# A decoder layer on 8 cores: last step of two norms on ScalarE, another order of loads, strips filled later

### Which function is being tuned?

```python
x = layernorm(x + self_attention(x))        # latent keys/values (GELU), causal softmax, output projection
x = layernorm(x + cross_attention(x, ctx))  # 375 keys, ALiBi bias, softmax, output projection
x = layernorm(x + moe(x))                   # router softmax, best 2 of 8 experts of 256x256
# layernorm(y) = (y - mean(y)) / sqrt(var(y) + 1e-5)
```

### What was edited?

`layernorm` of the first two norms leaves VectorE. GpSimd now also makes `below` = -mean * rstd, and ScalarE computes Identity(y * rstd + below). The third norm stays as it was. The second pair's `xT` is loaded from SyncE's list rather than ScalarE's; in that list the `slopes` stand ahead of all bias tables (`alibi`), `steps` behind the weights for keys and values, the two `after` waits are gone, and the rest is reordered. ScalarE fills `k_strips` (`strips_filled`, 0) behind the first four exps rather than first of all. TensorE's list, the others' lists and the table of PSUM banks are new throughout (cut here).

```diff
@@ -298,6 +299,9 @@
 
             def load_x(b):
                 sp.dma_start(x_in[b][:], x[b]).then_inc(x_loaded[b], 16)
+
+            def load_xT(p):
+                sp.dma_start(xT[p][:], x_turned[p]).then_inc(xT_loaded[p], 16)
 
             def load_queries():
                 const("queries", wq[:], w_queries)
@@ -361,13 +365,12 @@
                 sp.dma_start(out[b], y3[:]).then_inc(stored, 16)
 
             for step, *at in (
-                (load_causal,), (load_columns,), (load_queries,), (load_steps,), (load_x, 0), (load_keys,), (load_kv,),
-                (load_ctx, 0), (after, "xT"), (load_bias_rows,), (load_cross,), (load_x, 1), (load_alibi, 0),
-                (load_ctx, 1), (spread_keys, 0), (load_outs,), (load_alibi, 1), (load_near,), (load_ctx, 2),
-                (load_slopes,), (load_alibi, 2), (load_x, 2), (spread_keys, 1), (load_x, 3), (load_alibi, 3),
-                (after, "keys"), (load_ctx, 3), (spread_keys, 2), (stage_weights, 0), (stage_weights, 1),
-                (stage_weights, 2), (spread_keys, 3), (stage_weights, 3), (store, 0), (store, 1), (store, 2),
-                (store, 3),
+                (load_columns,), (load_causal,), (load_queries,), (load_keys,), (load_xT, 1), (load_ctx, 0),
+                (load_kv,), (load_steps,), (load_ctx, 1), (load_x, 0), (load_slopes,), (load_x, 1), (load_bias_rows,),
+                (load_outs,), (load_x, 2), (load_alibi, 0), (load_x, 3), (spread_keys, 0), (load_cross,),
+                (load_alibi, 1), (load_near,), (load_ctx, 2), (load_alibi, 2), (spread_keys, 1), (load_alibi, 3),
+                (stage_weights, 0), (load_ctx, 3), (spread_keys, 2), (stage_weights, 1), (stage_weights, 2),
...
@@ -678,8 +681,6 @@
             act.dma_start(xT[0][:], x_turned[0]).then_inc(xT_loaded[0], 16)
             act.wait_ge(s["minus_set"], 1)
             nc.scalar.activation(table_value[:], minus_one[:], ACT.Gelu)
-            awaited(act, "columns")
-            act.dma_start(xT[1][:], x_turned[1]).then_inc(xT_loaded[1], 16)
 
             def weights(k):
 
...
+            def layernorm(n, dst, y, b):
+
+                act.wait_ge(s[f"below{n}"], b + 1)
+                return nc.scalar.activation(dst[:], y[:], ACT.Identity, bias=below[n - 1][:, 0:1],
+                                            scale=rstd[n - 1][:, 0:1])
+
+            def norm_self(b):
+                since(act, s["x1T_mm"], b)
+                since(act, s["x1b_sb"], b)
+                layernorm(1, x1, y1, b).then_inc(s["x1_sb"], 1)
+
+            def norm_cross(b):
+                since(act, s["x2T_mm"], b)
+                since(act, s["moe_acc"], (b - 2) * EXPERTS + 1)
+                layernorm(2, x2[b % 2], y2, b).then_inc(s["x2_sb"], 1)
 
...
-                (strips_filled, 0), (latent, 0), (keys_self, 0), (values_self, 0), (latent, 1), (exps_self, 0, 0),
-                (keys_cross, 0, 0), (keys_cross, 0, 1), (exps_self, 0, 1), (exps_self, 0, 2), (exps_self, 0, 3),
-                (values_cross, 0, 0), (take_self, 0, 2), (keys_self, 1), (exps_self, 1, 0), (take_self, 0, 3),
-                (values_self, 1), (exps_self, 1, 1), (exps_self, 1, 2), (out_self, 0), (exps_self, 1, 3),
-                (take_self, 1, 1), (exps_self, 2, 0), (values_cross, 0, 1), (keys_cross, 1, 0), (take_self, 1, 2),
-                (att_self_turned, 0), (strips_filled, 1), (out_self, 1), (exps_self, 2, 1), (values_cross, 0, 2),
-                (take_self, 2, 0), (keys_cross, 1, 1), (exps_self, 2, 2), (x1_turned, 0), (exps_self, 2, 3),
-                (att_self_turned, 1), (take_self, 2, 2), (take_self, 2, 3), (exps_self, 3, 0), (values_self, 2),
...
+                (latent, 0), (keys_self, 0), (values_self, 0), (latent, 1), (exps_self, 0, 0), (keys_cross, 0, 0),
+                (exps_self, 0, 1), (exps_self, 0, 2), (exps_self, 0, 3), (keys_cross, 0, 1), (strips_filled, 0),
+                (exps_self, 1, 0), (take_self, 0, 2), (take_self, 0, 3), (values_cross, 0, 0), (exps_self, 1, 1),
+                (values_cross, 0, 1), (values_cross, 0, 2), (exps_self, 1, 2), (out_self, 0), (keys_self, 1),
+                (take_self, 1, 1), (exps_self, 1, 3), (take_self, 1, 2), (values_self, 1), (att_self_turned, 0),
+                (exps_self, 2, 0), (exps_self, 2, 1), (keys_cross, 1, 0), (values_cross, 1, 0), (strips_filled, 1),
+                (take_self, 2, 0), (out_self, 1), (norm_self, 0), (exps_self, 2, 2), (exps_self, 2, 3),
+                (keys_cross, 1, 1), (x1_turned, 0), (take_self, 2, 2), (att_self_turned, 1), (take_self, 2, 3),
+                (values_self, 2), (exps_self, 3, 0), (values_cross, 1, 1), (out_self, 2), (exps_self, 3, 1),
+                (keys_cross, 2, 0), (norm_self, 1), (exps_self, 3, 2), (keys_cross, 2, 1), (values_cross, 1, 2),
...
@@ -920,11 +939,6 @@
                 nc.vector.tensor_scalar(veps[n - 1][:], mv[n - 1][:, 1:2], EPS, None, ALU.add)\
                     .then_inc(s[f"veps{n}"], 1)
 
-            def layernorm(n, dst, y, b):
-                dve.wait_ge(s[f"rstd{n}"], b + 1)
-                return nc.vector.tensor_scalar(dst[:], y[:], mv[n - 1][:, 0:1], rstd[n - 1][:, 0:1],
-                                               ALU.subtract, ALU.mult)
-
             def att_self(b):
                 normalised("s", b, rsum_s, att_s)
 
...
             def norm_experts(b):
-                layernorm(3, y3, y3, b).then_inc(s["out_sb"], 1)
+                dve.wait_ge(s["rstd3"], b + 1)
+                nc.vector.tensor_scalar(y3[:], y3[:], mv[2][:, 0:1], rstd[2][:, 0:1], ALU.subtract, ALU.mult)\
+                    .then_inc(s["out_sb"], 1)
...
-                (take_self, 0, 0), (max_self, 1, 0), (max_self, 1, 1), (take_self, 0, 1), (max_self, 1, 2),
-                (max_self, 1, 3), (queries_self, 1), (max_self, 2, 0), (max_self, 2, 1), (take_self, 1, 0),
-                (att_self, 0), (take_self, 1, 3), (max_self, 2, 2), (max_self, 2, 3), (residual_self, 0),
-                (norm_self, 0), (take_self, 2, 1), (att_self, 1), (max_self, 3, 0), (max_self, 3, 1),
-                (queries_cross, 0), (max_self, 3, 2), (max_self, 3, 3), (residual_self, 1), (max_cross, 0, 0, 0),
-                (max_cross, 0, 0, 1), (max_cross, 0, 0, 2), (norm_self, 1), (take_self, 3, 0), (max_cross, 0, 0, 3),
-                (max_cross, 0, 1, 0), (att_self, 2), (max_cross, 0, 1, 1), (max_cross, 0, 1, 2), (max_cross, 0, 1, 3),
-                (max_cross, 0, 2, 0), (max_cross, 0, 2, 1), (queries_strips, 0, 0), (max_cross, 0, 2, 2),
...
+                (queries_self, 1), (take_self, 0, 0), (max_self, 1, 0), (max_self, 1, 1), (max_self, 1, 2),
+                (take_self, 0, 1), (max_self, 1, 3), (take_self, 1, 0), (att_self, 0), (max_self, 2, 0),
+                (max_self, 2, 1), (max_self, 2, 2), (max_self, 2, 3), (take_self, 1, 3), (residual_self, 0),
+                (take_self, 2, 1), (max_self, 3, 0), (max_self, 3, 1), (att_self, 1), (max_self, 3, 2),
+                (queries_cross, 0), (max_self, 3, 3), (residual_self, 1), (take_self, 3, 0), (max_cross, 0, 0, 0),
+                (max_cross, 0, 0, 1), (max_cross, 0, 0, 2), (max_cross, 0, 0, 3), (max_cross, 0, 1, 0),
+                (max_cross, 0, 1, 1), (max_cross, 0, 1, 2), (max_cross, 0, 1, 3), (queries_strips, 0, 0),
+                (queries_strips, 0, 1), (att_self, 2), (max_cross, 0, 2, 0), (max_cross, 0, 2, 1),
...
@@ -1137,11 +1143,19 @@
                 nc.gpsimd.tensor_tensor(rstd[n - 1][:], veps[n - 1][:], minus_half[:], ALU.pow)\
                     .then_inc(s[f"rstd{n}"], 1)
 
+            def mean_below(n, b):
+
+                pool.wait_ge(s[f"rstd{n}"], b + 1)
+                nc.gpsimd.tensor_scalar(below[n - 1][:], mv[n - 1][:, 0:1], rstd[n - 1][:, 0:1], -1.0, ALU.mult,
+                                        ALU.mult).then_inc(s[f"below{n}"], 1)
+
             def norm_self(b):
                 inverse_deviation(1, b)
+                mean_below(1, b)
 
             def norm_cross(b):
                 inverse_deviation(2, b)
+                mean_below(2, b)
 
             def norm_experts(b):
                 inverse_deviation(3, b)
...
             for step, *at in (
-                (lower_self, 0, 0), (lower_self, 0, 1), (lower_self, 0, 2), (lower_self, 0, 3), (bias_x, 0),
-                (lower_self, 1, 0), (lower_self, 1, 1), (keys_parts, 0, 0), (lower_self, 1, 2), (lower_self, 1, 3),
-                (lower_self, 2, 0), (keys_parts, 0, 1), (keys_parts, 1, 0), (lower_self, 2, 1), (lower_self, 2, 2),
-                (norm_self, 0), (lower_self, 2, 3), (bias_x1, 0), (keys_parts, 1, 1), (lower_self, 3, 0), (bias_x, 1),
...
+                (lower_self, 0, 0), (lower_self, 0, 1), (lower_self, 0, 2), (lower_self, 0, 3), (keys_parts, 0, 0),
+                (bias_x, 0), (lower_self, 1, 0), (lower_self, 1, 1), (lower_self, 1, 2), (lower_self, 1, 3),
+                (bias_x, 1), (keys_parts, 0, 1), (bias_x, 2), (lower_self, 2, 0), (lower_self, 2, 1),
```

(129 more changed lines are left out.)

99 lines of the change are left out of this document (11 added, 88 removed), and 70 rows, old and new, of the table BANKS.

### What did one profiled run look like?

One profiled execution on the slowest core, in us unless ns is written; L12 is line 12 of the kernel. 1 busy time (PEld: TensorE's weight loads), 2 busy tenths in 40 slices (PEclk: granted clock), 3 DMA queues, 4 the chain that ended last, 5 costly groups with the idle time before them and its releaser, 6 DMA issues. The chain is left out here.

```text
span 170.0 us, 4608 instructions; the slowest of 8 cores (159.2 to 170.0 us)
## 1 busy us (share of the span) xinstructions
PE 141.1 (83%) x1658; PEld 104.2 (61%) x1658; DVE 117.0 (69%) x452; ACT 72.6 (43%) x182; POOL 82.5 (49%) x111
## 2 busy tenths in 40 slices
PE   6556999999991998989999969089995699999930
PEld 2335679877861666778767757067674476777720
DVE  1030359676964688777595697956699868999892
ACT  3061475789512145843777547313344233400100
POOL 8300187788807019791439988900318335123221
PEclk9967599999999599999999999957999789999997
DMA  7898923569986000013602531000000000000000
GB/s 126 92 273 203 264 72 71 144 180 188 204 206 190 5 4 2 4 31 69 245 2 56 138 105 47 0 4 0 4 2 0 4 0 4 27 0 27 2 27 27
DMA packets 6051, 12.95 MB, mean 76 GB/s; under 512 B 1143, under 2 KB 3687, under 8 KB 6030
## 3 DMA queue, kind: packets, MB, share of 16 engines
q1 hardware_dynamic: 5742, 12.21, 31.0%
q10 hardware_dynamic: 288, 0.46, 0.8%
HBM read 10.67 MB, written 0.46 MB: 65 GB/s over the span
## 5 line engine op out<-in xcount | busy, mean ns | idle before, releaser
L957 DVE CUSTOM_DVE_ANT_0 lowered_x<-bank,alibi_sb 112x375 f32<-112x375 f32 x64 | 32.0, 543 | 11.0 <-PE bank L551 8.2
L788 ACT ACTIVATE probsT_x<-bank 128x336 f32<-128x336 f32 x64 | 23.8, 455 | 14.1 <-PE bank L573 13.9
L1181 POOL TENSOR_TENSOR probsT_x<-probsT_x,near_sb 119x448 f32<-119x448 f32 x16 | 18.2, 1137 | 14.2 <-ACT probsT_x L788 14.2
L1154 POOL TENSOR_TENSOR probs_s<-probs_s,nmax_s 112x448 f32<-112x448 f32 x16 | 14.7, 937 | 18.1 <-DVE nmax_s L890 18.1
L1137 POOL TENSOR_TENSOR rstd<-veps,minus_half 112x1 f32<-112x1 f32 x12 | 6.6, 551 | 26.8 <-DVE veps L920 26.8
L890 DVE CUSTOM_DVE_ANT_0 probs_s<-bank,causal_sb 112x112 f32<-112x112 f32 x64 | 13.0, 270 | 9.3 <-PE bank L467 9.3
L573 PE MATMUL bank<-q_strips,k_strips 32*128 32x112 f32 x384 | 15.4, 291 | 0.8 <-DMA k_strips<-k_x 0.3
L573 PEld LDWEIGHTS bank<-q_strips,k_strips 32*128 32x128 f32 x384 | 12.8, 191 | 4.7 <-issue 3.2
L925 DVE TENSOR_SCALAR x<-y,mv,rstd 112x256 f32<-112x256 f32 x8 | 11.4, 1428 | 3.9 <-POOL rstd L1137 3.7
L404 PE MATMUL bank<-xwkv,ctxT 128*128 128x256 f32 (+1 forms) x48 | 13.7, 410 | 0.3 <-DVE lows L957 0.3
L404 PE MATMUL bank<-ctxT,xwkv 128*128 128x375 f32 x32 | 13.6, 559 | 0.0
(11 more groups left out here) (123 smaller groups left out, 309.2 us busy)
## 6 DMA issues: line engine op xcount, KB each, us to landing
alibi_sb<-in_alibi_dram SPq DMA_DIRECT2D x4, 656.2 KB, 11.1
w_stage<-in_w_staged_dram SPq DMA_DIRECT2D x4, 512.0 KB, 4.3
ctxT<-in_ctx_turned_dram SPq DMA_DIRECT2D x4, 375.0 KB, 11.5
k_strips<-k_x SPq DMA_DIRECT2D x32, 46.9 KB, 2.5
near_sb<-in_near_dram SPq DMA_DIRECT2D x1, 833.0 KB
xwkv<-in_w_kv_dram SPq DMA_DIRECT2D x1, 512.0 KB, 11.2
w_cross_sb<-in_w_cross_dram SPq DMA_DIRECT2D x1, 512.0 KB, 12.8
xT<-in_x_turned_dram ACTq DMA_DIRECT2D x2, 224.0 KB, 6.9
```

Source lines behind the costliest of these rows:

```text
L788: nc.scalar.activation(probsT_x[quad % 3][:, :, r * T:(r + 1) * T], held["st", b, j, r][:, 0:NC * T].rearrange("p (c t) -> p c t", t=T), A ...
L957: nc.vector.tensor_tensor_reduce(out=lowered_x[n % 3][:], in0=held["sx", b, j, r][0:T, 0:KEYS], in1=alibi_sb[:, STRIPS * j + r, :], scale= ...
L1154: nc.gpsimd.tensor_tensor(lowered, lowered, least, ALU.subtract).then_inc(s["lowered_s_sb"], 1)
L1181: nc.gpsimd.tensor_tensor(probs, probs, near_sb[:, STRIPS * j:STRIPS * (j + 1), :] .rearrange("p h t -> p (h t)"), ALU.mult).then_inc(s["n ...
```

### How fast was the old version?

| what | value |
|---|---|
| device time, median of 3 runs | 171.25 us (170.45 to 171.78) |
| the profiled execution's own time | 171.77 us |
| its span on the slowest core | 170.0 us |
| spans of the 8 cores | 159.2 to 170.0 us |
| busy: TensorE matmul, VectorE | 141.1 us, 117.0 us |
| busy: GpSimd, ScalarE | 82.5 us, 72.6 us |
| first self-attention scores start on TensorE | 17.82 us |
| longest norm step on VectorE, as the chain that ended last has it | 128.81 to 133.37 us |
| ScalarE's copy of 128x256 elements of v_x, mean | 384 ns |
| VectorE's longest cast of a 112x2 tile (idxf, at 105.41 us) | 5.11 us |
| granted TensorE clock, mean per core | 0.906 to 0.961 |

### What was predicted before the run?

TensorE was taken to bound the kernel's middle (141.1 us busy in a span of 170.0). Gains of about 3, 3 and 3.5 us made 9.5, of which about 8 were kept: 163.0 us, between 158.5 and 168.5.

### Did it help?

Run time went down by 11.8%.

The changed kernel takes 0.8816 of the time before (95% interval 0.8755 to 0.8877): 171.3 us become about 151.0, a gain of 20 us where 8 were forecast. Of the changed kernel's profiled execution core 3, with an undisturbed clock, is read. For the kernels with few such times the mean span of all undisturbed cores of all executions is given too: 146.7 us for the changed kernel, 165.6 us for the kernel before on one of the two chips of the experiments and 164.7 and 164.8 us on the other.

What follows compares the result with a forecast made beforehand.

Steps and rivals of the forecast that it cites:

- The cast of 5.11 us stays in the program and may fall elsewhere: VectorE's 112x2 cast, stalled while GpSimd is busy: claimed to remain and perhaps move; no gain of its own in the sum.
- Stretches at the lower clock will move rather than vanish: TensorE's slow-clock stretches: claimed to shift, not disappear; one reason for keeping about 8 of 9.5 us.
- The start: Kernel start to first scores (17.82 us): later strip fill, earlier key weights and second x; scores about 3 us sooner.
- The late x at 48 to 55 us: GpSimd waits for x until 51.77 us, TensorE loses 3.44; earlier load and no VectorE norm queue: about 3 us.
- The norm step: VectorE's norm operation, 402 to 4550 ns, the long one at 128.81 to 133.37 us; on ScalarE about 3.5 us won.
- The other side: Norms queue behind exps or products, VectorE's stall moves, late bias tables delay first cross scores: about 174 us; slower: 0.05.

### Why the direction was right and the size wrong

**The main cause.** VectorE no longer stands behind GpSimd in small steps. With the norms' last step and the cast of the two expert numbers both on ScalarE, and all else as before, the kernel took 0.913 of the time before: 14.9 of the 20 us. The new start on top, in the old orders, brought it to 151.6 us in its best execution, where the changed kernel takes 151.0. The changed kernel gets the same mainly by its order of steps: with the norms put back on VectorE its undisturbed cores (granted clock over 0.95) span only about 2 us more in the mean, and the cast, which the change doesn't touch, falls into a gap of GpSimd and takes 0.17 us, not 5.11. The part of the cast is read from its trace; the changed kernel with the cast's wait put back was not run. Nothing in the change aims at the cast: that it escapes is luck of the new order, on all eight cores (at most 0.76 us); before, one core of eight escaped, by a pause of GpSimd of 0.09 us.

**"The cast of 5.11 us stays in the program and may fall elsewhere": this step failed.** The row was seen and its mechanism named, but it was put at nothing in the sum. Moved to ScalarE alone it brought 5 us (ratio 0.971); with the new start and the norms there already, it brought 6.5 in the mean of the cores (155.2 to 148.7 us; the slowest core 160.3 and 161.4 to 151.6 and 154.8). TensorE stood 4.5 us behind it, the longest of its waits before.

**"Stretches at the lower clock will move rather than vanish": failed.** This took 1.5 us off the sum of 9.5. With the cast's wait TensorE was granted 0.70 in the 10 us that hold the end of its idle time, a mean over its two levels (0.5 and 1, 1.2 and 2.4 GHz); without it 1.00. Undisturbed cores of the changed kernel were granted 0.973 to 0.991 over the span, those before 0.906 to 0.961. TensorE's busy time is 131.2 to 134.3 us on the undisturbed cores, against 135.9 to 141.4 before, for the same work. So a wait that is taken away gives back more than its own length: 4.6 us of waiting behind the cast were worth 6.5 in the mean of the cores, and 1.7 of that is TensorE's shorter busy time.

**The start, priced at 3 us: right in kind, too small.** The forecast was a first score about 3 us sooner, held by the key weights landing about 1 us sooner. Keys are multiplied at 8.84 us, not 12.89, and the scores start at 10.87, not 17.82: 7 us sooner against the slowest core before, 3 to 7 against the others. New loads and later fill alone gave 8 to 9 us (163.3 us in one execution), and 4 to 5 once VectorE's waits were gone (156.9 to 151.6; 4.1 in the mean of the cores). The fill was given too much of it: moved alone, it left the first scores at 17.61 us and cost 2.7%; by its trace the loads that wait for the filled strips then went out 4 us later (32.21 us, not 28.07).

**The late x at 48 to 55 us, priced at 3 us beside the others: its price was not isolated, and it must not be counted twice.** The wait is gone from the trace (TensorE's longest of this kind is 0.8 us, not 3.4). It goes with either part: with the norms on ScalarE and the old loads, GpSimd still waited 3.4 us for that x, but TensorE lost 0.56 there; with the new loads and the norms on VectorE it lost at most 0.54. The opposite was seen as well: the new orders with the old loads made GpSimd wait 20.14 us for an x, and the kernel was 1.9% slower than before.

**The norm step, priced at 3.5 us: too small in the old order, too large in the new.** The norms alone on ScalarE gave 7.5 us (ratio 0.956), part of it the wait for the late x just named. The reading of the one long step was right (128.81 to 133.36 us, while GpSimd works from 128.15 to 133.20), but the steps of 2.46 and 1.26 us and the clock were left out. In the new order, with the norms back on VectorE, their median was 413 ns and the longest 1453, and the undisturbed cores spanned up to 150.5 us, not 148.2. ScalarE's norm took 0.6 us, not 0.4.

The Trainium skill, "SBUF — State Buffer", section "Who interferes with whom", says that casts and `tensor_scalar` on VectorE can take the port pair that it shares with GpSimd, and that whoever issues first has the pair for its whole instruction, while the other stands. By that rule, the trace agrees on which steps are hit: both long kinds are of this form. It differs in the length: the cast stood for 5.11 us, over the rest of one GpSimd instruction (0.73 us) and three more (1.13, 2.34 and 1.12), not only to the end of the one that ran, and on the core where GpSimd paused for 0.09 us it ended in that pause.

**The other side.** The way to a slower kernel (ScalarE and GpSimd in fixed order, late bias tables) did not come about: ScalarE waited 4.4 us for norms, 4.2 of it in one of them, and TensorE stood 0.5 us behind ScalarE's norms; VectorE waited for no load at all (all on core 3).

### What carries over to other kernels?

Look for small VectorE steps with a maximum far above their minimum (169 ns and 5110 ns for a cast of two columns here), and lay GpSimd's timeline beside them: if they end where GpSimd's unbroken stretch ends, move the step to ScalarE or into a gap, and price it with what TensorE waits behind it and the lower clock after it. A gap is the weaker cure: here one of 0.09 us decided over 4 us of a cast. Gains of parts that take away the same wait don't add (new start and norms), those of parts with waits of their own did (norms and cast), so test them together as well as alone. A new order and a new list of loads belong together: the new orders without the new loads lost 1.9%, the later fill without them 2.7%.
